# Attention with a gated mixture of experts on eight cores: alternating slots, one instruction over two banks, sums spread over the value rows

### What is the reference?

```python
# per batch entry: x [256,128], ctx [1601,128], 16 heads of 64, 7 routed experts + 1 shared, hidden 352
n = layernorm(x)
q = (einsum('bsd,dhf->bshf', n, Wq) + bq) / sqrt(64)
k = einsum('bsd,dhf->bshf', ctx, Wk) + bk
v = einsum('bsd,dhf->bshf', ctx, Wv) + bv
probs = softmax(einsum('bqhf,bkhf->bhqk', q, k), axis=-1)
x = x + tanh(g_xattn) * (einsum('bqhf,hfd->bqd', einsum('bhqk,bkhf->bqhf', probs, v), Wo) + bo)
n = layernorm(x)
p = sigmoid(n @ Wr * routing_bias)            # top 2 of 7, shares p / sum of the two
x = x + tanh(g_ffn) * (shared(n) + sum_e share[e] * expert_e(n))
# expert(n) = (silu(n @ wg) * (n @ wu)) @ wd
```

### Which lines change?

- Slots alternate: in every second one TensorE does keys, queries, values and projection, which use the whole array; in the others it does the weighted values of two units and the sums, whose outputs lie in 64 partitions each.
- Weighted values of head `h` now go to partitions `64h` to `64h+63` of the value bank, summed over all key tiles in place. Before, each head had a part in either half of the partitions, and the projection added them. The projection is now 2 products of full depth in place of 4.
- The sums of a pair are 2 products of a ones matrix with the added probabilities, spread over the same rows as the values. VectorE takes the reciprocal of 128 x 256 and scales the values ahead of the projection; the projection is then added to `x1` in one instruction. For the last pair, TensorE sums the last unit's probabilities itself.
- The `R` ring has 4 banks in place of 5 and `W` 3 in place of 2. One ScalarE exponential and one VectorE maximum cover both heads' banks.
- The expert's trailing rows are padded with zeros once, and each part is made by one instruction.
- Context, `x` and the output are laid out with consecutive rows in one partition; three loads change their place, and the first values come later in the start.

```diff
-NR_BANKS, NW_BANKS = 5, 2
+NR_BANKS, NW_BANKS = 4, 3
...
+def whole(j, u):
+    return (NU * j + u) % 2 == 0
...
+def values_after(j, u):
+    if not whole(j, u):
+        units = [NU * j + u - 2, NU * j + u - 1]
+    else:
+        units = [NU * j - 1] if u == 0 else []
+    units = [(U // NU, U % NU) for U in units if U >= 0]
+    return [at for at in units if not (u == 1 and at[0] == j - 1)]
...
+        return R[:, i:i + 2, :]
...
-    xv = x.rearrange("(t p) d -> p t d", p=P)
+    xv = x.rearrange("(p t) d -> p t d", t=QT)
+    cv = ctx[0:(KT - 1) * P, :].rearrange("(p t) d -> p t d", t=KT - 1)
...
+        sp.wait_ge(ctx_loaded[2], 16)
         sp.dma_start(wq_raw[:, REST], flat(Wq)[:, REST]).then_inc(wq_loaded, 16)
...
             for h in range(2):
                 act.wait_ge(row_done[h], ROW_AT[("S", j, u)] + 1)
-                act.activation(probs[0:n, U % RING, h, 0:m * SQ], r_bank(("S", j, u, h))[0:n, 0:m * SQ], ACT.Exp).then_inc(exp_done, 1)
+            act.activation(probs[0:n, U % RING, :, 0:m * SQ], r_banks(("S", j, u))[0:n, :, 0:m * SQ], ACT.Exp).then_inc(exp_done, 1)
...
+            act.activation(dsum[:, :], w_bank(("den", j))[:, 0:SQ], ACT.Copy).then_inc(den_read, 1)
...
-            act.activation(w[:, 0, full], w_raw[:, k, full], ACT.Copy)
-            act.activation(w[0:n, 0, tail], w_raw[0:n, k, tail], ACT.Copy).then_inc(we_hi, 1)
+            act.activation(w[:, 0, :], w_raw[:, k, :], ACT.Copy).then_inc(we_hi, 1)
...
+            dve.tensor_reduce(cmax[:, j % 2, :, :, u].rearrange("p t h -> p h t"),
+                              r_banks(("M", j, u)).rearrange("p h (t k) -> p h t k", t=QT)[:, :, :, 0:w], AX.X, ALU.max).then_inc(max_done, 1)
...
+            dve.reciprocal(rden[:, :], w_bank(("den", j))[:, 0:SQ] if j == NP - 1 else dsum[:, :]).then_inc(div_done, 1)
...
+            dve.scalar_tensor_tensor(o_sb[:, j % 2, :], PV[:, 0:SQ] if j == NP - 1 else o_raw[:, :], tg[:, 0:1], rden[:, :],
+                                     ALU.mult, ALU.mult).then_inc(o_norm, 1)
...
-            for i in range(2 * QT):
-                dve.scalar_tensor_tensor(x1[:, i % QT, :], w_bank(("o", j))[:, i * D:(i + 1) * D], rden[:, j % 2, i:i + 1], x1[:, i % QT, :],
-                                         ALU.mult, ALU.add).then_inc(acc_done, 1)
+            dve.tensor_tensor(x1[:, :, :], w_bank(("o", j))[:, 0:QT * D].rearrange("p (t d) -> p t d", t=QT), x1[:, :, :],
+                              ALU.add).then_inc(acc_done, 1)
...
-            dve.tensor_tensor(w[:, 1, full], w_raw[:, k, full], w[:, 0, full].bitcast(F32), ALU.subtract)
-            dve.tensor_tensor(w[0:n, 1, tail], w_raw[0:n, k, tail], w[0:n, 0, tail].bitcast(F32), ALU.subtract).then_inc(we_lo, 1)
+            dve.scalar_tensor_tensor(w[:, 1, :], w_raw[:, k, :], ones[:, 0:1], w[:, 0, :].bitcast(F32), ALU.mult, ALU.subtract).then_inc(we_lo, 1)
...
+            for i in range(m):
+                for h in range(2):
+                    last = pe.matmul(PV[half_rows(h), 0:SQ], vs[0:w, q % 2, t0 + i, 2 * (j % 2) + h, :],
+                                     probs[0:w, U % RING, h, i * SQ:(i + 1) * SQ], start=(t0 + i == 0), stop=(t0 + i == KT - 1),
+                                     skip_group_check=True)
...
-            for i in range(2 * QT):
-                h, t = i // QT, i % QT
-                last = pe.matmul(bank[:, 2 * i:2 * i + 2], den[:, j % 2, h, t * P:(t + 1) * P], ones[:, 0:2], start=True, stop=True)
+            for h in range(2):
+                last = pe.matmul(bank[half_rows(h), 0:SQ], ones[:, 0:DH], den[:, j % 2, h, 0:SQ], start=True, stop=True, skip_group_check=True)
...
-                last = pe.matmul(bank[:, i * D:(i + 1) * D], o_sb[:, j % 2, i * P:(i + 1) * P], wo2[:, 2 * j + h, :], start=True, stop=True)
+            for t in range(QT):
+                last = pe.matmul(bank[:, t * D:(t + 1) * D], o_sb[:, j % 2, t * P:(t + 1) * P], wo2[:, j, :], start=True, stop=True)
...
         transpose_ctx(2)
-        values(0, 0)
-        keys(0, 1)
         transpose_ctx(3)
         maxima(0, 0)
+        keys(0, 1)
+        values(0, 0)
         maxima(0, 1)
...
+                if (j, u) == (NP - 1, NU - 1):
+                    weighted_values(j, u - 2)
+                    sum_last_probabilities()
+                    weighted_values(j, u - 1)
+                    weighted_values(j, u)
```

More of the change, by code:

```diff
@@ L44 @@
 KEEP_WARM = 24
-NR_BANKS, NW_BANKS = 5, 2
+NR_BANKS, NW_BANKS = 4, 3
 BQ, BK, BV = 0, NP, 2 * NP
[L49 to L59, removed]
-def keys_in(j, u):
-    at = {0: (j + 1, 1), 1: (j + 1, 2), 3: (j + 1, 3), 5: (j + 2, 0)}.get(u)
-    return at if at and at[0] < NP else None
+NB = 3 * NP
@@ new lines, with value_groups @@
+EXPERT_IN = {at: e for e, at in enumerate(((2, 1), (3, 0), (4, 1), (5, 0), (6, 1), (6, 3), (7, 0), (7, 2)))}
+EXPERT_LO_IN = {(j, u + 2): e for (j, u), e in EXPERT_IN.items()}
+VALUES_IN = ((0, 2, 4, 4), (1, 1, 5))
+def whole(j, u):
+    return (NU * j + u) % 2 == 0
+def value_groups(j, u):
+    slots, q = VALUES_IN[j % 2], j // 2 + 1
+    return [(q, i + (len(VALUES_IN[0]) if j % 2 else 0)) for i, at in enumerate(slots) if at == u and q < H // QH]
+def keys_in(j, u):
+    e = 1 - j % 2
+    at = {1 - e: [(j + 1, 2)], 3 - e: [(j + 1, 3), (j + 2, 0)], (6 if e else 5): [(j + 2, 1)]}.get(u, [])
+    return [(jj, c) for jj, c in at if jj < NP]
@@ L68, in maxima_in, with queries_in, rows_in @@
+def queries_in(j, u):
+    return j + 2 if u == (3 if j % 2 else 2) and j + 2 < NP else None
 def maxima_in(j, u):
-    at = (j + 1, u + 1) if u + 1 < NU else (j + 2, 0)
+    at = (j + 1, u + 2) if u + 2 < NU else (j + 2, u + 2 - NU)
     return at if at[0] < NP else None
[L74 to L86, removed]
+def rows_in(j, u):
+    return j + 1 if u == (5 if j % 2 else NU - 1) and j + 1 < NP else None
@@ new lines, in sums_in, with division_in, project_in @@
+def sums_in(j, u):
+    return j - 1 if u == (2 if j % 2 else 3) and j else None
+def division_in(j, u):
+    return j - 1 if u == 4 and j else None
+def project_in(j, u):
+    return j - 1 if u == (5 if j % 2 else NU - 1) and j else None
+def values_after(j, u):
[5 more added lines that the diff above has]
+    return [at for at in units if not (u == 1 and at[0] == j - 1)]
@@ L87, in small_jobs, with full_jobs @@
+def full_jobs(j, u):
+    jobs = [] if rows_in(j, u) is None else [("mT", rows_in(j, u))]
+    keys = keys_in(j, u)
+    jobs += [("K", *at) for at in keys[:1]]
+    if queries_in(j, u) is not None:
+        jobs.append(("q", queries_in(j, u)))
+    jobs += [("K", *at) for at in keys[1:]]
+    jobs += [("V", *at) for at in value_groups(j, u)]
+    if project_in(j, u) is not None:
+        jobs.append(("o", project_in(j, u)))
     if (j, u) == (1, 5):
@@ L105, in bank_order @@
                 jobs.append(("M", *maxima_in(j, u)))
[L106 removed]
+            jobs += full_jobs(j, u)
+            if sums_in(j, u) is not None:
+                jobs.append(("den", sums_in(j, u)))
     jobs += [("den", NP - 1), ("o", NP - 1)]
@@ L294, in _ @@
         load_ctx(0)
-        for a in range(2):
-            sp.dma_start(brow[2 * NP:2 * NP + H, a * DH:(a + 1) * DH], bv).then_inc(bias_loaded, 16)
         load_ctx(1)
@@ L363, in value_bias_row @@
             pool.wait_ge(wv_split, 2)
[L364 to L371, removed]
+            steps[0] += 1
+            pool.tensor_tensor(bvw[:, :, :], wo2[:, :, :], bcol[:, BV:NB].unsqueeze(2).to_broadcast([P, NP, D]), ALU.mult).then_inc(pool_step, 1)
+            pool.wait_ge(pool_step, steps[0])
+            half = NP // 2
             while half:
@@ L401, in add_probabilities, with zero_padding @@
                                    ALU.add).then_inc(den_added, 1)
+        def zero_padding():
+            pool.wait_ge(ctx_ps, len(CTX_GROUPS))
+            pool.wait_ge(crow_ps, 1)
+            pool.wait_ge(den_added, den_count(1, NU - 2))
+            pool.memset(w_raw[HT[2][1]:P, :, 2 * HID + 2 * D:WCOLS], 0.0).then_inc(pad_zero, 1)
+            pool.wait_ge(pad_zero, 1)
         def fold_probabilities(j):
@@ L422, in _ @@
             for u in range(1, NU):
+                if (j, u) == (1, NU - 1):
+                    zero_padding()
                 add_probabilities(j, u)
@@ L482, in exponentials, with copy_sums @@
                 act.wait_ge(row_done[h], ROW_AT[("S", j, u)] + 1)
-                act.activation(probs[0:n, U % RING, h, 0:m * SQ], r_bank(("S", j, u, h))[0:n, 0:m * SQ], ACT.Exp).then_inc(exp_done, 1)
+            act.activation(probs[0:n, U % RING, :, 0:m * SQ], r_banks(("S", j, u))[0:n, :, 0:m * SQ], ACT.Exp).then_inc(exp_done, 1)
         def copy_o(j):
-            for s in range(2):
-                act.wait_ge(pv_done[s], NU * (j + 1))
-            act.activation(o_sb[:, j % 2, :], PV[:, :], ACT.Copy).then_inc(o_copied, 1)
+            for h in range(2):
+                act.wait_ge(pv_done[h], NU * (j + 1))
+            if j:
+                act.wait_ge(o_norm, j)
```

(142 more changed lines are left out.)

112 lines of the change are left out of this document (55 added, 57 removed), and 4 rows, old and new, of the table FIRST.

### Where does the old version spend its time?

The page is one execution under the profiler, slowest core; times in us unless marked ns, Lnnn a source line. Parts: engine busy times, 40 slices in busy tenths (PEclk is TensorE's granted clock), DMA queues, the critical chain, the costliest instruction groups (busy, mean ns, idle before and its releaser), DMA issues.

```text
span 248.5 us, 5518 instructions; the slowest of 8 cores (244.2 to 248.5 us)
## 1 busy us (share of the span) xinstructions
PE 237.2 (95%) x2090; PEld 182.1 (73%) x2090; DVE 174.0 (70%) x340; ACT 129.2 (52%) x258; POOL 128.8 (52%) x92
## 2 busy tenths in 40 slices
PE   5888799999999999999999999999999998999995
PEld 5566677777876787677678776876676765899994
DVE  1539764567657695979597969887884256559875
ACT  2443465554455556646574566546624633066763
POOL 4398037699874747575755675577569400100000
PEclk9999999999999999999999999999999999799999
DMA  4993000000023002110220113000000000000000
GB/s 117 218 187 57 3 1 3 0 4 3 1 65 112 3 0 87 38 51 9 81 81 10 36 55 89 0 3 0 3 0 3 1 3 0 3 0 1 3 0 21
DMA packets 11368, 8.39 MB, mean 34 GB/s; under 512 B 1534, under 2 KB 10960, under 8 KB 11344
## 3 DMA queue, kind: packets, MB, share of 16 engines
q1 hardware_dynamic: 11024, 7.92, 12.6%
q10 hardware_dynamic: 320, 0.14, 0.2%
HBM read 7.92 MB, written 0.13 MB: 32 GB/s over the span
## 4 chain that ended last, share of the span: by engine, by line
PE 87%; DVE 5%; DMA 3%; ACT 1%; SPq 1%; issue 1%; POOL 1%; DVEq 0%; ACTq 0%
PE PV L1013 20%; PE W L899 17%; PE R L995 15%; PE R L989 9%; PE R L1136 6%; PE R L965 4%; PE W L1033 3%; DMA wv_raw<-in_L_xattn_Wv 3%; PE W L1024 3%; DVE cmax L623 3%; PE PV L1168 2%; PE PV L1044 1%; PE W L1168 1%; PE W L1136 1%; PE W L974 1%
## 5 line engine op out<-in xcount | busy, mean ns | idle before, releaser
L483 ACT ACTIVATE probs<-R 128x512 f32<-128x512 f32 (+1 forms) x112 | 57.3, 563 | 77.7 <-PE R L995 66.3
L397 POOL TENSOR_TENSOR den<-den,probs 128x1024 f32<-128x1024 f32 x28 | 66.5, 2376 | 33.2 <-ACT probs L483 32.3
L623 DVE TENSOR_REDUCE cmax<-R 128x2 f32<-128x512 f32 (+1 forms) x112 | 65.1, 627 | 26.3 <-PE R L965 26.3
L1013 PE MATMUL PV<-probs,vs 128*64 128x256 f32 (+1 forms) x416 | 57.1, 393 | 0.1
L995 PE MATMUL R<-qT,kT 64*128 64x256 f32 (+1 forms) x624 | 45.7, 276 | 0.0
L995 PEld LDWEIGHTS R<-qT,kT 64*128 64x128 f32 (+1 forms) x624 | 43.7, 181 | 2.0
L1013 PEld LDWEIGHTS PV<-probs,vs 128*64 128x64 f32 (+1 forms) x416 | 24.9, 136 | 18.0 <-ACT probs L483 6.3
L394 POOL TENSOR_TENSOR den<-probs 128x1024 f32<-128x1024 f32 x7 | 16.6, 2373 | 23.8 <-ACT probs L483 23.8
L899 PE MATMUL W<-ctxT,wk_s 128*128 128x512 f32 (+1 forms) x96 | 28.4, 406 | 0.4 <-DVE kT L616 0.4
L616 DVE SCALAR_TENSOR_TENSOR kT<-W,bcol,kT 128x512 fp32r<-128x512 f32 (+1 forms) x32 | 20.2, 630 | 11.4 <-ACT kT L463 11.4
L899 PE MATMUL W<-wv_s,ctxT 128*128 128x256 f32 (+1 forms) x156 | 25.3, 296 | 1.8 <-POOL wv_s L350 0.9
(11 more groups left out here) (136 smaller groups left out, 283.5 us busy)
## 6 DMA issues: line engine op xcount, KB each, us to landing
w_raw<-in_L_ffn_routed_gate SPq DMA_DIRECT2D x7, 176.0 KB, 2.5
w_raw<-in_L_ffn_routed_up SPq DMA_DIRECT2D x7, 176.0 KB, 2.4
wo<-in_L_xattn_Wo SPq DMA_DIRECT2D x2, 512.0 KB, 11.6
w_raw<-in_L_ffn_routed_down SPq DMA_DIRECT2D x14, 64.0 KB, 2.2
ctx_raw<-in_ctx SPq DMA_DIRECT2D x3, 256.0 KB, 5.3
wq_raw<-in_L_xattn_Wq SPq DMA_DIRECT2D x1, 448.0 KB, 8.2
wk_raw<-in_L_xattn_Wk SPq DMA_DIRECT2D x1, 448.0 KB, 9.0
wv_raw<-in_L_xattn_Wv SPq DMA_DIRECT2D x1, 384.0 KB, 9.8
```

Source lines behind the costliest of these rows:

```text
L397: pool.tensor_tensor(den[:, j % 2], den[:, j % 2], probs[:, U % RING], ALU.add).then_inc(den_added, 1)
L483: act.activation(probs[0:n, U % RING, h, 0:m * SQ], r_bank(("S", j, u, h))[0:n, 0:m * SQ], ACT.Exp).then_inc(exp_done, 1)
L623: dve.tensor_reduce(cmax[:, j % 2, :, h, u], r_bank(("M", j, u, h)).rearrange("p (t k) -> p t k", t=QT)[:, :, 0:w], AX.X, ALU.max).then_in ...
L1013: last = pe.matmul(PV[side * DH:(side + 1) * DH, h * SQ:(h + 1) * SQ], vs[0:w, q % 2, kt, a, :], probs[0:w, U % RING, h, i * SQ:(i + 1) * ...
```

### What were the times without the change?

| what | value |
|---|---|
| median of 3 runs | 250.35 us (249.57 to 250.99) |
| profiled execution | 250.47 us, span of its slowest core 248.5 us |
| TensorE busy | 237.2 us (95%) |
| VectorE busy | 174.0 us (70%) |
| ScalarE busy | 129.2 us (52%) |
| GpSimd busy | 128.8 us (52%) |
| chain that ended last | 87% on TensorE, 5% VectorE, 3% DMA |

### What happened to the run time?

Run time went down by 1.7%.

The changed kernel takes 246.28 us (median of 4, 245.56 to 246.59) against 250.36 us for the kernel before (median of 4): a ratio of 0.983 with an interval of 0.980 to 0.987. In some executions one die shows a lower granted clock, and the ratios leave these out. The span of the profiled execution falls from 248.5 to 243.8 us.

What follows compares the result with a forecast made beforehand. The prediction took TensorE, busy for 95% of the span, to bound the kernel: 250.35 - 7 (sums and projection) - 5 (grouping) - 2.5 (start) - 1 (end), about 235, plus 1.5 given back: 236.5 us, range 229.5 to 244.

Steps and rivals of the forecast that it cites:

- off the path: ScalarE and VectorE: they lose fixed costs by taking two banks at once, but are not on the path; no gain counted.
- allowance of 1.5 us: Whole kernel: 1.5 us given back from the forecast gain, since paired banks are released later.
- Sums and projection: Each head pair on TensorE: half the projection and two sum products remain of 1.99 us; 0.9 us less, about 7 over eight.
- Grouped slots: Weighted values on TensorE: units grouped back to back, some 28 slots lose one change of array shape; about 5 us less.
- 0.65 us for a short unit: Weighted values: time read for the short unit, beside 1.08 us for a whole one, 1.73 us apart.
- 0.19 us for one change of shape: Weighted values: 1.73 us apart against 1.54 back to back in the tail, so 0.19 us go with each change.
- The even spread over all pairs: Loop over eight head pairs: the forecast 12 us spread evenly, 1.5 us less in each pair.
- The start: Up to the first scores: values loaded behind the first maxima and context read in longer runs; 2.5 us less.
- The end: Last weighted values to end of additions: fold goes, sums run earlier, an unpriced reciprocal of 256 columns comes in; 1 us less.
- The rival on paired banks and the reciprocal: Four paired banks and long reciprocal: TensorE waits 0.35 us in 56 slots, 20 us, about 255 us; slower given 0.06.

### Why was the prediction wrong?

**The step that failed: VectorE was called off the path, and its new waits were priced at nothing but an allowance of 1.5 us.** The largest single cause is the place of four of the eight expert splits. They were moved into the last two head pairs, where TensorE waits for VectorE. The prediction does not mention the splits. The table of their slots is part of the change:

```diff
-EXPERT_IN = {(j, u): 2 * (j - 2) + (u == 5) for j in range(2, 6) for u in (2, 5)}
-EXPERT_LO_IN = {(j, u + 1): e for (j, u), e in EXPERT_IN.items()}
...
+EXPERT_IN = {at: e for e, at in enumerate(((2, 1), (3, 0), (4, 1), (5, 0), (6, 1), (6, 3), (7, 0), (7, 2)))}
+EXPERT_LO_IN = {(j, u + 2): e for (j, u), e in EXPERT_IN.items()}
```

The kernel before had two splits in each of pairs 2 to 5. The change puts one in each of pairs 2 to 5 and two in each of pairs 6 and 7. There the low part of a split (3.4 us on VectorE beside GpSimd's additions, 1.35 alone) stands ahead of the maximum rows of pair 7 and of the last pair's additions, which run on VectorE too. TensorE waits 2.59 us ahead of pair 7. On five of eight cores its clock then fell, to 0.59 on four of them, where the next slot took 4.1 to 4.2 us in place of 2.58. Ahead of the last sums it waits 1.6 us, where the kernel before waited 1.0. With only the splits put back, two in each of pairs 2 to 5, these waits are 0.65 and 0.34 us, and the kernel took 241.77 us (0.958 of the kernel before, which took 252.57 on that chip) where the change itself took 246.13 (0.974; before: 252.42). That is 4.4 us less, or 2.6 to 2.9 in the span of the median core, while the forecast gain was missed by 9.8. With the splits in their late slots but VectorE's low part left out for the last four experts, the ratio was 0.953 and pair 6 took the same 19.19 us: so it is VectorE's instruction that counts. The kernel before, given the same late slots, went from 252.57 to 259.46 us.

**Sums and projection, forecast 0.9 us a pair: right.** They went from 1.99 us of TensorE's time to 1.12, 0.87 less.

**Grouped slots, forecast 5 us: about right where nothing else stood in the way.** With the sums' part, the forecast was 1.5 us a pair; pairs 2 to 5 took 89.38 us in place of 96.46, 1.77 each. With all eight splits back in these pairs, as before, it is 1.37 each. The reading behind the forecast was less sound than its sum. Its 0.65 us for a short unit stands on a row that ended with the view, at 138 us: the whole group there has 8 products and takes 1.08 us. A real short unit takes 0.65 us too (at 150.74 us), by luck. And its 0.19 us for one change of shape compares durations, which overlap. Start to start, two units of weighted values in a row hold TensorE 1.88 us in place of twice 1.01, 0.14 less, or 3.9 us over 28 such places; the rest of what pairs 2 to 5 gained is in other groups. The Trainium skill, TensorEngine Tiling (Array Packing), Key Properties, says that a change of tiling mode drains TensorE. By that rule fewer changes of shape would give time back, and this agrees in direction; no run here isolates one change of shape.

**The even spread over all pairs: wrong for pairs 0 and 1.** Each was to give 1.5 us; they gave 0.1 and 0.0. TensorE's work did shrink there, from 22.05 to 20.96 us and from 23.81 to 22.78 us on core 0, but idle time came in its place: 1.0 us in pair 0 and 1.1 in pair 1, where the kernel before had none and 0.05. (Most of what left pair 0 is one unit of weighted values, about 1 us, that now comes in pair 1.) In pair 0 TensorE waits 0.6 us in the first slot for a bank of maxima, where the two banks of a maximum come free together, behind VectorE, and 0.4 us at the end for the maximum rows of pair 1. In pair 1 it waits 1.1 us for a small bank that waits for the keys' low part, which stands on VectorE behind the first reciprocal and scaling. With the reciprocal cut to an eighth this wait stayed at 1.08 us, as the scaling took 2.17 us there in place of 1.17. Pair 0 also has no sums and no projection of an older pair, so 0.9 of its 1.5 us could not exist.

**The start, forecast 2.5 us: too large.** The first scores came 1.0 us earlier in the median of the cores (26.9 in place of 27.9); on core 0, the slowest of before, it was 2.4. The forecast priced one core. In the changed kernel 1.2 us of waiting for a bank of maxima lie right ahead of the first scores. The context's new layout and the values' new place are not told apart by any run.

**The end, forecast 1 us less: it grew by 2.4.** From the last slot to the end it is 43.5 us in place of 41.1. With the splits moved back it is 42.3, so late splits are half of it. The other half fits the long reciprocal in series: sums, then 1.76 us of reciprocal over 256 columns, 0.48 us of scaling, and only then the projection, where 0.18 us over 4 columns ran beside the projection before. A reciprocal over 32 columns made the end 1.0 us shorter. The forecast also read this stretch on a core at a low clock: from the last weighted values to the end of the additions it took 6.44 us, with a clock of 0.71 over 2.75 us of it, where core 1 took 5.77. So 0.7 us of the stretch that was priced is the clock of that core and not the work.

**The rival on paired banks and the reciprocal, 0.35 us of waiting in each slot: not in each slot, but its mechanism did occur.** In pairs 2 to 5 TensorE is idle for 0.2 of 89.4 us with both in place. In pair 6, where the slots have fewer small jobs, TensorE waits 1.17 and 0.59 us for banks that a two-bank exponential frees, in the changed kernel and also with the splits moved back or the late low parts left out; the kernel before has no such wait. TensorE's work in pair 6 fell from 20.0 to 16.7 us, and with the splits moved back the pair still took 19.19. No run split the paired instructions or gave the ring its fifth bank again, so what they cost is read from the trace. The division with an eighth of its columns made the kernel 2.5 us faster (243.63 against 246.13), 1.7 on the median core, where the end gave 1.0; pair 6 stayed at 21.0 us.

**What is left over.** With the splits moved back, the stretches add up to 7.4 us less than before (medians over the cores: start 1.15, pairs 0 and 1 0.1, pairs 2 to 5 5.5, pairs 6 and 7 1.9, the end 1.2 more). The forecast had 15.5 before an allowance of 1.5. Of the 8 us that are missing still, pairs 0 and 1 are 2.9, the end 2.2, the start 1.35, pairs 6 and 7 1.1, and pairs 2 to 5, which then carry all the splits, 0.5. For these no run took the cause away, except the share of the reciprocal in the end.

### What carries over to other kernels?

When work off the critical path changes its slot, price it in the new slot: list what else the same engine does there, and which of it TensorE waits for next. A table of constants can count as much as the rewritten instructions: the slots of the expert splits were worth 4.4 us here, and the whole change gained 4.1. And a gain read from a steady stretch holds for that stretch: count the pairs, or the tiles, in which both the old cost and the cover for new waits exist. Pair 6 had less work on TensorE to cover an exponential with, and pairs 0 and 1 lost in new waits what TensorE saved there.

### What did the hardware show that was not expected?

- A VectorE instruction with two SBUF inputs that starts during a GpSimd addition ends only after it. These two are from the timeline of the changed kernel, GpSimd and VectorE on core 0:

```profile
104.31 2.38 POOL L439 TENSOR_TENSOR den<-den,probs 128x1024 f32<-128x1024 f32 x1 [1.28 <-ACT probs L536]
```
```profile
104.54 3.30 DVE L744 SCALAR_TENSOR_TENSOR w_spare<-w_raw,ones,w_spare 128x1088 fp32r<-128x1088 f32 x1
```

  GpSimd ends at 106.69, VectorE at 107.84, 1.15 us later; the same instruction takes 1.34 us where GpSimd is idle. So it did not run slower, it waited. The Trainium skill, SBUF — State Buffer, Who interferes with whom, calls the port pair of the two engines an exclusive lock. The trace agrees: the addition still had 2.15 us to go, and 3.30 us is this rest and nearly the whole instruction.
- The same held for a multiplication by a constant with one SBUF input: 2.44 us beside GpSimd, 0.28 alone. With it in the place of the reciprocal the kernel took 250.46 us, more than the change at 246.13.
- The reciprocal was not held: 1.74 or 1.75 us each time in the loop, beside GpSimd's additions or not. From 32 to 256 columns of SBUF it went from 0.35 to 1.75 us, so 6.25 ns a column (1.40 / 224); 256 columns from PSUM took 1.76 us.
- The same pause did not do the same to the clock on every core. After TensorE's pause of 2.6 us ahead of pair 7 the granted clock of the next slot was 0.59 on seven of 16 cores (two executions of the changed kernel), 0.65 and 0.71 on two more, and 1.00 on the other seven. 0.59 is near the lower of the two levels (1.2 of 2.4 GHz); on core 0 that slot took 4.15 us in place of 2.58. With a pause of 0.65 us at the same place it stayed at 1.00 on all 16 cores (one execution with the splits moved back, one with the late low parts left out).
